# Attention and mixture-of-experts kernel: head 1's weight load later, weight stores earlier, bias load among the constants, gate tasks in one run

### What is the reference?

```python
q = (x @ Wq).reshape(B, T, H * R, D)      # B 4, T 1024, H 8, R 2, D 128
k = (x @ Wk).reshape(B, T, H, D)
v = (x @ Wv).reshape(B, T, H, D)
log_g = log_sigmoid(GATE_OFFSET + x @ Wg)
logG = cumsum(log_g, axis=1)
a = (q @ k.T * scale) ** 2 * exp(logG_t - logG_s)     # causal
y = (a @ v) / (a.sum(-1) + 1e-6)
x = layernorm(x + y @ Wc + bc)
# then a mixture of 64 experts (top 6, capacity 768) and a shared one, added to x
x = layernorm(x + ffn(x))
```

### What was edited?

Five things move. The load, split and low part of head 1's weights go from before the gates of batch 0 to behind head 0's projections and the load of the third decay block. The stores of the split `w`, `wv` and `wc` of head 0 go the other way, ahead of the gates. The bias `bc` is loaded on ScalarE's DMA queue as a fourth constant (the first waits for constants now count 64), and `table` is issued ahead of `wg`; the load of the first input block `acc` is no longer behind head 1's load. At the three later batch boundaries the five gate tasks run one behind the other ahead of the ten projection tasks, from unit 1, where before two projections stood between them, from unit 0.

```diff
@@ schedule()
         do(what + "_rest", 0)
-    do("w_in", 1)
-    do("w_split", 1)
-    do("w_rest", 1)
     do("acc_in", 0)
     do("acc_add", 0, 0)
     do("acc_add", 0, 1)
+    for what in ("w", "wv", "wc"):
+        do(what + "_out", 0)
     gates = gate_tasks(0)
...
     do("decay_in", 0, 2)
-    for what in ("w", "wv", "wc"):
-        do(what + "_out", 0)
+    do("w_in", 1)
+    do("w_split", 1)
+    do("w_rest", 1)
     do("w_out", 1)
...
         if at == 0 and n < LAST:
+            if (n + 1) % H == 0:
+                must += gate_tasks((n + 1) // H)
             must += qkv_tasks(n + 1)
-            if (n + 1) % H == 0:
-
-                g_rows0, g_rows1, g_turn, g_sums, g_cum = gate_tasks((n + 1) // H)
-                must = [g_rows0, g_rows1, must[0], g_turn, must[1], g_sums, g_cum] + must[2:]
-
-            must_at = {15: (0, 2) + tuple(range(4, 17)), 10: (0, 5, 7, 8, 10, 11, 13, 14, 15, 16), 6: (0, 5, 8, 11, 14, 16)}[len(must)]
+
+            must_at = {15: (1, 2) + tuple(range(4, 17)), 10: (0, 5, 7, 8, 10, 11, 13, 14, 15, 16), 6: (0, 5, 8, 11, 14, 16)}[len(must)]
@@ sp_program, acc_in
-                if b == 0:
-                    e.dma_start(bc_all[:, :], bc.partition_broadcast(P)).then_inc(s_bias, 16)
@@ pe_program, dve_program
-            once.wait_ge(s_const, 48)
+            once.wait_ge(s_const, 64)
@@ act_program
+            e.dma_start(tab[:, :], table).then_inc(s_const, 16)
             e.dma_start(wg_raw[:, :, :], wg).then_inc(s_const, 16)
-            e.dma_start(tab[:, :], table).then_inc(s_const, 16)
             e.dma_start(gw_raw[:, :, :], gw).then_inc(s_const, 16)
+            e.dma_start(bc_all[:, :], bc.partition_broadcast(P)).then_inc(s_const, 16)
@@ pool_program, acc_add
-                once.wait_ge(s_bias, 16)
+                once.wait_ge(s_const, 64)
```

More of the change, by code:

```diff
@@ L733, in build @@
             sum1 = [sb(last, f"sum1_{n}", [P, DT, C]) for n in range(BLOCKS)]
-        s_const, s_bias, s_ones, s_init, s_tab = (signal(k) for k in ("s_const", "s_bias", "s_ones", "s_init", "s_tab"))
+        s_const, s_ones, s_init, s_tab = signal("s_const"), signal("s_ones"), signal("s_init"), signal("s_tab")
         s_spare = signal("s_spare")
```

### What does the profiler show before the change?

How to read it: one execution, slowest core, us unless ns; L and a number is a source line. 1 busy time by engine, 2 the same in 40 slices (tenths; PEclk the granted TensorE clock), 3 DMA queues, 4 the chain that set the end, 5 groups by cost and what they waited for, 6 DMA issues and landing times.

```text
span 2325.7 us, 38655 instructions
## 1 busy us (share of the span) xinstructions
PE 2202.4 (95%) x14776; PEld 1988.5 (85%) x14776; DVE 1327.2 (57%) x2870; ACT 1201.3 (52%) x2230; POOL 817.2 (35%) x791
## 2 busy tenths in 40 slices
PE   8999999999999999999999999998798999999980
PEld 7999998998989899898989989897687888888870
DVE  4444444454655454555445455555667888888863
ACT  4544444454444444444445444444345777777763
POOL 3111112000014500002440000261345788888785
PEclk9999999999999999999999999999899999999995
DMA  5866721122113222211322211231558988898857
GB/s 190 321 263 263 292 80 60 45 62 83 50 53 120 90 57 65 66 51 54 122 87 57 79 52 50 59 98 48 207 172 281 210 198 213 199 215 200 213 81 234
DMA packets 152704, 310.60 MB, mean 134 GB/s; under 512 B 26528, under 2 KB 88224, under 8 KB 152512
## 3 DMA queue, kind: packets, MB, share of 16 engines
q1 hardware_dynamic: 103888, 251.98, 32.3%
q0 software_dynamic: 48192, 55.68, 12.4%
q10 hardware_dynamic: 432, 0.40, 0.1%
HBM read 168.01 MB, written 149.34 MB: 136 GB/s over the span
## 4 chain that ended last, share of the span: by engine, by line
PE 81%; DVE 7%; issue 4%; ACT 3%; POOL 2%; DMA 2%; POOLq 0%; ACTq 0%; SPq 0%; DVEq 0%
PE bank L818 50%; PE bank L1172 20%; PE bank L828 6%; PE bank L1185 2%; PE bank L1274 2%; POOL y_part L2070 2%; DMA y_part<-y_e,row_token 1%; DVE ub L1670 1%; ACT q_hi L1399 0%; DVE stats L1984 0%; DVE bank L1854 0%; DVE bank L1851 0%; POOL slots L2060 0%; ACT x1t_hi L1441 0%; DVE xe_lo L1921 0%
## 5 line engine op out<-in xcount | busy, mean ns | idle before, releaser
L1172 PEld LDWEIGHTS bank<-v,a 128*128 128x128 f32 x4608 | 604.2, 191 | 44.1 <-ACT a L1423 0.8
L1172 PE MATMUL bank<-v,a 128*128 128x129 f32 x4608 | 617.4, 275 | 0.6 <-ACT a L1423 0.6
L2070 POOL DMA_INDIRECT y_part<-y_e,row_token x264 | 412.4, 1562 | 99.4 <-issue 82.6
L2039 POOL TENSOR_TENSOR decay_all<-decay_all,tab 128x128 f32<-128x128 f32 x128 | 61.7, 482 | 943.6 <-DMA decay_all<-decay_dram 943.3
L1419 ACT ACTIVATE a<-bank,c_s 128x512 f32<-128x512 f32 x384 | 263.3, 686 | 181.5 <-PE bank L818 168.1
L1423 ACT ACTIVATE a<-ub 128x512 f32<-128x512 f32 (+1 forms) x256 | 133.9, 524 | 380.3 <-DVE ub L1670 369.9
L2060 POOL DMA_INDIRECT slots<-rows,slot_u x192 | 189.7, 988 | 283.6 <-PE bank L1172 123.7
L818 PE MATMUL bank<-q_hi,k_hi 128*128 128x512 f32 (+1 forms) x640 | 262.4, 410 | 11.5 <-DVE ub L1670 9.8
L1649 DVE TENSOR_TENSOR q_lo<-bank,q_hi 128x512 fp32r<-128x512 f32 x128 | 88.5, 691 | 278.1 <-ACT q_hi L1399 278.1
L818 PE MATMUL bank<-q_lo,k_hi 128*128 128x512 f32 (+1 forms) x640 | 237.8, 372 | 0.0
L818 PE MATMUL bank<-q_hi,k_lo 128*128 128x512 f32 (+1 forms) x640 | 236.9, 370 | 0.0
(11 more groups left out here) (215 smaller groups left out, 4911.7 us busy)
## 6 DMA issues: line engine op xcount, KB each, us to landing
slots<-acc SPq DMA_DIRECT2D x65, 816.0 KB, 7.8
w_raw_f<-in_wffn SPq DMA_DIRECT2D x66, 624.0 KB, 5.2
xr<-slots SPq DMA_DIRECT2D x64, 544.0 KB, 5.5
decay_all<-decay_dram SPq DMA_DIRECT2D x128, 128.0 KB, 3.2
w_hi<-w_dram SPq DMA_DIRECT2D x24, 384.0 KB, 4.4
w_lo<-w_dram SPq DMA_DIRECT2D x24, 384.0 KB, 5.0
sum<-y_part SPq DMA_DIRECT2D x16, 512.0 KB, 9.7
wc_hi<-wc_dram SPq DMA_DIRECT2D x24, 256.0 KB, 2.7
```

The lines of the kernel that those rows point to most:

```text
L1172: ins = e.matmul(dst[:, tt, r, :], a32[u % NA][:, r, t0:t0 + P], v[n % 3][:, s, :], start=(s == 0 and r == 0), stop=(s == 2 * g + tt), ski ...
L2039: e.tensor_tensor(arg[:, GROUP:GROUP + P], arg[:, P:GROUP], mask, ALU.add)
L2070: e.indirect_dma_start(out=y_part[part], out_offset=bass.IndirectOffsetOnAxis(ap=token, axis=0), in_=y_e[y][:, j, :], in_offset=None, boun ...
```

### What were the times without the change?

| what | value |
|---|---|
| median of three runs | 2327.61 us (2322.29 to 2329.48) |
| the profiled execution: time, span | 2327.61 us, 2325.7 us |
| PE, DVE, ACT, POOL busy | 95%, 57%, 52%, 35% |
| chain that ended last | PE 81%, DVE 7%, issue 4%, ACT 3% |
| last constant (`gw_raw`) landed, by the chain | 1.63 + 6.53 = 8.16 us |
| TensorE granted clock, 50 to 100 us | 1.00 |

### What was expected?

TensorE was taken to bound the kernel, busy for 95% of the span, so only its waits count. The terms 3.0 - 0.5 + 3.6 gave about +6 against 2327.6 us: 2333 us, range 2326 to 2341.

### What happened to the run time?

New time over old: 1.0061, so slower.

| | before | changed |
|---|---|---|
| median of 12 runs | 2330.11 us | 2346.46 us |
| lowest and highest | 2322.29, 2340.21 | 2338.23, 2348.63 |
| profiled execution: time, span | 2327.61, 2325.7 us | 2347.68, 2345.8 us |

The ratio is 1.0061, 95% interval 1.0046 to 1.0076: slower by 14.2 us, with 10.7 to 17.7 us in the interval. That is the ratio of the means, 2331.1 and 2345.2 us; the medians lie 16.4 us apart. The busy times hardly moved (page of the changed kernel, parts 1 and 4): the loss is waiting and clock, not work.

What follows compares the result with a forecast made beforehand.

Steps and rivals of the forecast that it cites:

- head 1's weights: At the x9 run beginning with head 1's first projection: low half ready at 44.9 us, wanted at 41.94; about +3.0 us.
- start: In the first 42 us: about 1.9 us saved at the log-gate operation, constants about 0.8 us later; net about -0.5 us.
- boundaries: At the three later batch boundaries: gate sums wait for the log-gate chain, 1.2 us a time; +3.6 us.
- The gain that was forecast: At the start: GpSimd's bias addition, some 5 us earlier, no longer stretches the log-gate operation; about 1.9 us saved.

### Why was the prediction wrong?

It said: slower by about 6 us, from three terms (head 1's weights +3.0, start -0.5, boundaries +3.6), at 2333 us in a range up to 2341. Measured: +14.2 us (ratio 1.0061, 1.0046 to 1.0076), a median of 2346.5 us. The direction was right, and so were the two places of the main loss; both large terms were too small, at 0.5 and 0.6 of what the traces show, and the start was no gain in the profiled execution.

**The main cause: head 1's weights are loaded too late, worth 6.3 to 6.8 us, not 3.0.** With that move alone the kernel took 6.8 us more (4.0 to 9.3), and with it undone in the changed kernel 7.9 us (5.6 to 10.3) were left of 14.2, so 6.3 us went, give or take about 4. The step that failed is the forecast that the low half of these weights would be ready 3.0 us after TensorE wants them, with the matmuls behind it at their usual speed. The load stands behind the third decay load, which waits for the first mask exponential. From the end of that exponential to the end of the low half it took 7.7 us (41.2 to 48.9), and TensorE had other work for 3.4 of them. Two parts of the term were missed.

- The forecast had the load landed 3.7 us after the exponential, going by an earlier load of the same size that took about 3 us; it landed after 4.9 us, 0.4 for the issue of the decay load ahead of it and 4.56 for itself. TensorE waited 4.4 us, where 3.0 were forecast. With the load left early and only the split late it waited 1.8 us and the kernel took 1.9 us more (-0.9 to 4.4), so most of the term is the load. The weight stores are no part of it: the late load took 4.56 us with the stores moved ahead and 4.57 with them right behind it.
- TensorE's clock was taken as full. Late in the 4.4 us wait the granted clock fell to the lower of its two levels, 1.2 GHz, for 3.4 us in the changed kernel and 6.8 us with the move alone (a mean of 0.83 and 0.66 over 45 to 55 us), and the nine matmuls behind the wait took 3.81 and 4.21 us instead of 2.05. That is 1.8 to 2.2 us on top of the wait. By the Trainium skill ("TensorE: Matmul & The Clock Gate", "What's actually happening"), the two states that one sees are 1.2 GHz when idle and 2.4 GHz when busy; the trace agrees, with starts 0.43 us apart for 128x512 at the one level and 0.23 at the other.

**The boundaries cost 5.9 us, not 3.6.** The changed gate order alone gave +7.5 us (3.7 to 11.2) by the measured times and +1.97, +1.90, +1.99 us across the three boundaries by the trace. The forecast saw one new wait, ahead of the sums, at 1.2 us; it is 1.7, for the log-gate chain and a projection's addition of 0.6 us behind it, which frees the PSUM bank that the sums need. It missed another of 1.4 us: the second half of the cumulation needs a spare PSUM bank which VectorE frees only after the copy of the first half and a projection's addition that stands in its queue. It also missed a gain: the old order waited 1.7 us at the first boundary and 2.4 us at the two others for GpSimd's low part of the new batch's input; starting one unit later left none and 0.7 us of that. So the waits themselves add 1.4 us at each boundary (1.7 + 1.4 - 1.7 at the first, 1.7 + 1.4 + 0.7 - 2.4 at the others) of the 1.9 to 2.0; the last half microsecond isn't assigned to a wait. The clock fell at boundaries 2 and 3 in both profiled executions, behind the input wait before (771 and 1174 us) and behind the gate waits after (796 and 1202 us), so it is no part of the difference between them.

Spreading the gate tasks over more units took both waits away and yet took 3.7 us more than the kernel before (0.9 to 6.8). A late part of the normalised output held TensorE for 1.9 us at each boundary, the clock fell at that wait, for 6.8 us more in all than in the kernel before (about 3.2 us, an estimate), and the crowded end of the head cost 1.4 to 1.6 us each time. So the two waits come from too short a distance, and not all of the loss can be had back by distance. Which of these three would be left with another spacing was not tried.

**The start was forecast at -0.5 us; the profiled execution of the changed kernel stood 2.7 us behind at the first unit.** Three things went into that.

- The gain that was forecast came, by 1.9 us: GpSimd's bias addition began 3.6 us earlier (17.2 against 20.8 us), and the log-gate operation took 0.22 us instead of 2.13. It comes from the input block being loaded sooner, as the same gain stands in the kernel that moved nothing but head 1's load. The Trainium skill ("SBUF — State Buffer", "Terms") calls the port pair of VectorE and GpSimd exclusive, "the loser fully blocks"; the rows agree: the stretched operation ended when the first of the two additions was about over (23.25 against 23.17 us), and with the constants alone changed the addition met VectorE's operation just before instead, which then took 1.96 us in place of 0.22.
- The constants came 2.1 us late, where 0.8 was forecast (10.27 against 8.16 us; 1.3 to 1.5 us late where the input block was not loaded beside them). The forecast stopped there. VectorE's first low part of the input now began 0.1 us behind GpSimd's low part of head 0's weights, at 11.06 against 10.92 us, where before it had begun 1 us ahead of it, and took 2.8 us instead of 1.2. So TensorE's first real matmul began 3.7 us late, at 14.03 instead of 10.31; 1.3 us of this came back, as TensorE no longer had to wait between the first six matmuls and the rest.
- The clock fell at 11.2 us, and 24 matmuls took 7.50 us. Nine of them started 0.43 us apart instead of 0.23, which is about 1.8 us, an estimate; without it the start would be about 0.9 us behind. The clock also fell there in kernels whose first 11 us are those of the kernel before, so it can't be charged to the change for sure; but TensorE had idled 6.7 us ahead of its first matmul, against 2.0 before, and no run parts the two.

In the changed kernel with only the head 1 load put back, the first unit began 0.24 us earlier than before. That is near the forecast by luck: the bias addition stood where it had stood, and the log-gate operation was 1.2 us shorter only because it began 1.3 us later under it.

**The last 6 us between the two profiles are no effect of the change.** In the experts, nearly all of it in the last 75 us, the changed trace falls back another 6.1 us. All six experiments do the same against this one trace of the kernel before, by 5.0 to 6.6 us, the one whose time is unchanged (+0.5 us) among them. The trace of before was short there: its execution lies 3.5 us below the mean of its runs, that of the changed kernel 2.4 us above. Without that stretch the two traces differ by 14.1 us. That this is the measured 14.2 is in part luck, as 14.1 holds the fall of the clock at the start; without it the traces give about 12.3 us (6.1 for head 1's weights, 5.9 for the boundaries, 0.9 for the start, less 0.6 ahead of the experts), which is inside 10.7 to 17.7.

The early weight stores were not tried by themselves. With everything but the late load in place the start stood at -0.24 us, so they neither won nor lost anything visible there, though they no longer stand among the loads at 39 to 45 us.

### What carries over to other kernels?

Don't place a load behind an issue that waits for compute: its latency, the issue ahead of it and the splits behind it start only then (7.7 us here), and the consumer waits for what its other work doesn't cover (4.4 us). Price such a new TensorE wait together with the slower matmuls behind it, here 4.4 + 2 us. When dependent small tasks are moved next to each other, go through every resource between them, the spare banks and what else stands in the queue of the engine that frees them, and not through the data chain alone. When something at the start comes later, ask which operation of another engine it now starts behind: 2.1 us at the constants became 3.7 us at TensorE.

### What did the runs show of the hardware that was not expected?

After the same 80 warm-up matmuls the granted clock rose to full at different times from run to run, and what followed went with it. In four profiles it rose at 4.3 to 4.6 us and fell again at 11.1 to 11.5 us, for 3.4 or 6.8 us; in four it rose at 5.1 to 6.7 us and stayed up past the gates. Both groups hold kernels with the same first 11 us: the kernel before and the two with only the gate order changed are in the second, the one with only head 1's split moved is in the first. At the first unit the runs of the first group stood 1.1 to 2.7 us behind, those of the second 0 to 0.6 us ahead of the kernel before, so a single profile of the start carries up to 2 us of this.

One fall of the clock for 3.4 us in a busy stretch costs about 1.6 us: with the head 1 load late the trace has no fall at boundaries 2 and 3, where the kernel before has one each, and it gains 1.6 us at both (offset 7.99 to 6.35, and 6.38 to 4.82); with only the split late it is the same, 1.6 us at both. The wait of 2.4 us for the new input is in all three traces, and the clock fell behind it in the kernel before alone. So a wait of this length may or may not bring it down, and single traces differ by 1.6 us for it.
